# The order of the prologue in a two-layer conditioned linear-attention kernel: bias sums, FiLM product and key moves in other places

### Which function is being tuned?

```
xn = layernorm(x) * g + b
q, k, v = xn @ Wq + bq, xn @ Wk + bk, xn @ Wv + bv          # masked rows: k = -inf, v = 0
q = softmax(q, within a head); k = softmax(k, along the sequence)
y = q @ (k^T v)                                             # per head
scale, shift = split(silu(cond) @ film_W + film_b)          # film_W: 1024 x 1024, one row per sequence
h = layernorm(y) * (1 + scale) + shift
out = x + silu(h) @ film_out_W + film_out_b
```

### What was edited?

Only the order of work in the prologue and in step 0 changes; nothing is computed otherwise, with one exception: the row maxima of Wv come from ScalarE (`weight_abs`) where VectorE took them with one reduction.

- Loads: Wq and Wv follow the first x directly; all four quarters of the FiLM weight go behind the second x, the last one into the buffer of the values (free once the masks are transposed).
- TensorE: ahead of the first keys stand the bias sums of Wq and Wv and no FiLM product; the whole FiLM product stands between queries and values. The four key tiles follow each other.
- The bounds of Wq are made ahead of step 0, and the bound, shift and split of the weights are placed otherwise on VectorE and ScalarE.
- The normalization of the second x comes after the key maxima (VectorE) and after the exponentials of the keys (ScalarE); the moves of the first three key tiles go ahead of half of the second x's moves.
- The bound of the output weight is taken late on VectorE, after the third low half of the keys.

```diff
--- before.py
+++ after.py
@@ -111,7 +111,7 @@
 
         stage = {"yh": yh[:, :, :], "xr": xr[1][:, :, :],
                  "hT": hT[:, :, :, :].rearrange("p a k n -> p (a k n)").bitcast(F32).rearrange("p (k n) -> p k n", k=NC)}
-        quarters = ((stage["yh"], stage["hT"], stage["xr"], stage["yh"]), (raw(1), raw(2), raw(3), raw(1)))
+        quarters = ((stage["yh"], stage["hT"], stage["xr"], vtmp), (raw(1), raw(2), raw(3), raw(1)))
         weights = ((raw(0), raw(1), raw(2), raw(3)), (raw(1), raw(2), raw(3), raw(WK, 0)))
         qrow = qT[:, :, :, :].rearrange("p a k n -> p (a k n)").bitcast(F32).rearrange("p (k n) -> p k n", k=NC)
         brow = ([qrow[0:1, m, :] for m in range(3)], [raw(0)[0:1, m + 1, :] for m in range(3)])
@@ -257,7 +257,7 @@
 
             def load_film(q):
                 if q == 3:
-                    sp.wait_ge(pe_film, 1)
+                    sp.wait_ge(pe_masks, 1)
                 sp.dma_start(quarter(0, q), w[0][4].rearrange("(k p) n -> p k n", p=P)[:, :, 256 * q:256 * q + 256]).then_inc(s_film[0][q], 16)
 
             def load_weight(m):
@@ -271,13 +271,13 @@
             sp.dma_start(gb[0:B, :, :].rearrange("p a n -> p (a n)"), cond).then_inc(s_cond, 16)
             for t in range(NT):
                 sp.dma_start(xin[0][:, t, :], x_rows[0][:, t, :]).then_inc(s_x0[t] if t < NT - 1 else s_x, 16)
+            load_weight(WQ)
+            bias_row(WQ, "bq", s_bc)
             sp.dma_start(vtmp[0:B, 0, :].bitcast(I32), mask0).then_inc(s_small, 16)
             sp.dma_start(vtmp[0:B, 1, :], mask1).then_inc(s_small, 16)
             norm_rows(1, s_rows1)
-            load_film(0)
-            load_film(1)
-            load_weight(WQ)
-            bias_row(WQ, "bq", s_bc)
+            load_weight(WV)
+            bias_row(WV, "bv", s_bv)
 
             def x_move(w, t, side):
                 n0 = count(sp, 4 * w + t + 1)
@@ -372,16 +372,18 @@
 
                 v = u - 1
                 if Bu is None:
-                    for t in range(NT):
-                        x_move(1, t, 1)
-                    load_x(2, 0, *N2)
+                    x_move(1, 0, 1)
+                    x_move(1, 1, 1)
                     load_mask(1, *N)
                     key_move(0, 0)
                     key_move(0, 1)
+                    key_move(0, 2)
+                    x_move(1, 2, 1)
+                    x_move(1, 3, 1)
+                    load_x(2, 0, *N2)
                     query_move(0, 0)
-                    key_move(0, 2)
+                    key_move(0, 3)
                     query_move(0, 1)
-                    key_move(0, 3)
                     query_move(0, 2)
                     query_move(0, 3)
                     store_film_rows(0)
@@ -434,13 +436,11 @@
             for t in range(NT):
                 x_move(0, t, 0)
             sp.dma_start(xin[1][:, :, :], x_rows[1]).then_inc(s_x, 16)
-            load_weight(WV)
-            bias_row(WV, "bv", s_bv)
-            load_film(2)
+            for q in range(4):
+                load_film(q)
+            load_weight(WO)
             sp.wait_ge(pe_pro, 2)
             film_vectors(0)
-            load_film(3)
-            load_weight(WO)
             sp.dma_start(bo[:, :], vec[0]["bo"].rearrange("(a n) -> a n", a=1).to_broadcast((P, D))).then_inc(s_bo, 16)
 
             def plain_step(u):
@@ -568,11 +568,11 @@
                     pool.wait_ge(s_bo, 16)
                     for t in range(NT):
                         residual(0, 0, t)
-                    x_lo(1, 2)
-                    x_lo(1, 3)
                     mask_add(1, 0)
                     value_scales()
                     weight_lo(0, WV)
+                    x_lo(1, 2)
+                    x_lo(1, 3)
                     for t in range(NT):
                         query_norm(t)
                         query_lo(t)
@@ -773,35 +773,35 @@
                         extra[name]()
 
                 if Bu is None:
-                    x_next(0)
-                    x_next(1)
+                    split_weight(0, WQ)
                     key_exp(0)
-                    split_weight(0, WQ)
-                    x_next(2)
-                    x_next(3)
                     key_exp(1)
                     weight_abs(WO)
                     key_exp(2)
                     key_exp(3)
+                    x_next(0)
+                    x_next(1)
+                    query_exp(0)
                     split_weight(0, WV)
                     scale_weight(0, WV)
                     k_hi(0)
-                    query_exp(0)
                     k_hi(1)
-                    film_abs()
                     query_exp(1)
+                    x_next(2)
+                    x_next(3)
                     k_hi(2)
+                    query_exp(2)
+                    k_hi(3)
                     q_hi(0)
-                    k_hi(3)
-                    query_exp(2)
                     q_hi(1)
                     query_exp(3)
                     v_hi(0)
                     v_hi(1)
                     q_hi(2)
+                    q_hi(3)
                     v_hi(2)
+                    film_abs()
                     v_hi(3)
-                    q_hi(3)
                     split_weight(0, WO)
                     scale_weight(0, WO)
                     return
@@ -895,11 +895,12 @@
             nc.scalar.activation(th[0:B, :, :].rearrange("p a n -> p (a n)"), gb[0:B, :, :].rearrange("p a n -> p (a n)"),
                                  ACT.Tanh, scale=0.5).then_inc(act_pro, 1)
             weight_abs(WK)
+            weight_abs(WQ)
             for t in range(NT):
                 x_norm(0, 0, t)
                 x_hi(0, t)
             split_weight(0, WK)
-            weight_abs(WQ)
+            weight_abs(WV)
 
             def film_early(q):
                 act.wait_ge(dve_wlo, 2)
@@ -985,11 +986,7 @@
 
             def row_bound(m):
 
-                if m == WV:
-                    dve.wait_ge(s_w[0][m], 16)
-                    link(nc.vector.tensor_reduce(kam[:, m, :], wraw(0, m), AX.X, ALU.max, apply_absolute_value=True))
-                else:
-                    dve.wait_ge(act_abs, (WK, WQ, WO).index(m) + 1)
+                dve.wait_ge(act_abs, m + 1)
                 if m < WO:
                     g = cols[:, G:G + NC]
                     link(tt(kam[:, m, :], kam[:, m, :], g, ALU.mult))
@@ -1229,48 +1226,55 @@
 
                 if Bu is None:
                     key_max(0)
+                    row_bound(WV)
+                    spread_max(0, WV)
+                    weight_shift(0, WV)
+                    weight_lo(0, WQ)
+                    key_max(1)
+                    key_max(2)
+                    key_max(3)
                     for t in range(NT):
                         x_stats(1, 1, t)
                     x_mean(1)
-                    row_bound(WV)
                     all_masked(0, 0)
-                    weight_shift(0, WQ)
-                    weight_scale(0, WQ)
-                    query_constants(0)
-                    spread_max(0, WV)
-                    weight_lo(0, WQ)
-                    key_max(1)
-                    weight_shift(0, WV)
-                    key_max(2)
-                    key_max(3)
+                    embedding()
+                    value_tables()
+                    query_max(0)
+                    query_shift(0)
+                    key_sum()
                     weight_scale(0, WV)
-                    key_sum()
+                    value_constants(0)
+                    query_max(1)
+                    query_shift(1)
+                    k_lo(0)
+                    k_lo(1)
+                    query_total(0)
+                    query_part(0)
+                    query_factor(0)
+                    query_total(1)
+                    query_max(2)
+                    query_part(1)
+                    query_shift(2)
+                    query_factor(1)
+                    k_lo(2)
                     row_bound(WO)
                     spread_max(0, WO)
-                    value_constants(0)
-                    film_read(0, 0)
-                    film_read(0, 1)
-                    weight_scale(0, WO)
-                    query_max(0)
-                    query_shift(0)
-                    film_rows_first(0)
-                    k_lo(0)
-                    query_after(1)
-                    film_rows_second(0)
-                    spread_max(0, FILM)
-                    k_lo(1)
-                    query_after(2)
-                    k_lo(2)
                     query_after(3)
-                    v_lo(0)
                     k_lo(3)
-                    v_lo(1)
                     query_total(3)
                     query_part(3)
                     query_factor(3)
-                    film_scale(0)
+                    weight_scale(0, WO)
+                    film_read(0, 0)
+                    film_read(0, 1)
+                    film_rows_first(0)
+                    v_lo(0)
```

(46 more changed lines are left out.)

### What did one profiled run look like?

The page is one execution under the profiler, slowest core; times in us unless marked ns, Lnnn a source line. Parts: engine busy times, 40 slices in busy tenths (PEclk is TensorE's granted clock), DMA queues, the critical chain, the costliest instruction groups (busy, mean ns, idle before and its releaser), DMA issues.

```text
span 1616.4 us, 29082 instructions
## 1 busy us (share of the span) xinstructions
PE 1570.9 (97%) x9442; PEld 796.3 (49%) x9442; DVE 1362.5 (84%) x2588; ACT 815.9 (50%) x1460; POOL 1055.3 (65%) x1089
## 2 busy tenths in 40 slices
PE   7899999999999999999999999999999999999998
PEld 3445444555444554455544455455455555545554
DVE  6988787798888889898879887888888888888876
ACT  4664445444454444655546544445555544455532
POOL 3676666567665566667776766666776667667644
PEclk9999999999999999999999999999999999999999
DMA  9546887578765567656768575767666666766556
GB/s 294 113 110 154 206 176 153 117 177 210 146 134 126 144 150 150 134 141 141 160 163 169 112 157 147 159 141 171 137 147 151 156 162 149 149 151 142 122 113 143
DMA packets 598655, 245.66 MB, mean 152 GB/s; under 512 B 544822, under 2 KB 553030, under 8 KB 598556
## 3 DMA queue, kind: packets, MB, share of 16 engines
q1 hardware_dynamic: 591756, 234.98, 64.9%
q10 hardware_dynamic: 6800, 9.44, 1.8%
HBM read 76.44 MB, written 33.69 MB: 68 GB/s over the span
## 4 chain that ended last, share of the span: by engine, by line
PE 64%; DVE 14%; POOL 7%; issue 5%; DMA 5%; SPq 3%; ACT 2%; DVEq 0%; POOLq 0%; ACTq 0%
PE ps L1566 54%; PE ps L1613 4%; PE ps L1633 4%; DVE yh L1152 2%; POOL qf L481 2%; POOL xr L481 1%; POOL qhl L481 1%; DMA hT<-hhl 1%; DMA x_mid<-xr 1%; DVE yh L1210 1%; SPq L309 1%; DVE khl L1218 1%; DVE ybs L1133 1%; PE ps L1538 1%; POOL hhl L481 1%
## 5 line engine op out<-in xcount | busy, mean ns | idle before, releaser
L1566 PE MATMUL ps<-wsp,xT 128*128 128x512 f16 x3072 | 676.9, 379 | 10.6 <-DVE qf L1183 6.0
L1566 PEld LDWEIGHTS ps<-wsp,xT 128*128 128x128 f16 x3072 | 295.8, 98 | 366.4 <-DVE qf L1183 13.8
L1566 PE MATMUL ps<-xT,wsp 128*128 128x512 f16 x1536 | 353.8, 380 | 2.7 <-DMA xT<-khl 2.7
L1566 PE MATMUL ps<-wsp,hT 128*128 128x512 f16 x1536 | 340.3, 379 | 8.1 <-DMA hT<-hhl 7.2
L481 POOL TENSOR_TENSOR xr<-xin,bo 128x512 f32<-128x512 f32 x128 | 159.9, 1281 | 161.0 <-DMA out<-xr 81.4
L481 POOL TENSOR_TENSOR xh<-xh 128x512 f16<-128x512 f32 x126 | 149.6, 1187 | 147.8 <-ACT xh L697 146.9
L1566 PEld LDWEIGHTS ps<-wsp,hT 128*128 128x128 f16 x1536 | 148.5, 98 | 193.9 <-DMA hT<-hhl 18.2
L705 ACT ACTIVATE kf<-kf,nkmax 128x512 f32<-128x512 f32 x128 | 91.6, 716 | 295.1 <-DVE nkmax L1128 295.0
L1566 PEld LDWEIGHTS ps<-xT,wsp 128*128 128x128 f16 x1536 | 146.6, 98 | 163.0 <-issue 5.6
L481 POOL TENSOR_TENSOR qhl<-qf,qhl 128x512 f16<-128x512 f32 x126 | 149.6, 1187 | 95.1 <-ACT qhl L765 95.1
L481 POOL TENSOR_TENSOR qf<-qf,rq 128x512 f32<-128x512 f32 x128 | 181.2, 1415 | 36.8 <-DVE rq L1198 36.8
(11 more groups left out here) (149 smaller groups left out, 2011.4 us busy)
## 6 DMA issues: line engine op xcount, KB each, us to landing
gb<-film_rows SPq DMA_DIRECT2D x32, 512.0 KB, 4.6
x_mid<-xr SPq DMA_DIRECT2D x64, 256.0 KB, 5.0
xin<-x_mid SPq DMA_DIRECT2D x16, 1024.0 KB, 5.4
out<-xr SPq DMA_DIRECT2D x64, 256.0 KB, 4.5
xin<-in_x SPq DMA_DIRECT2D x15, 1024.0 KB, 5.3
madd<-in_mask_BxS_ik SPq DMA_DIRECT2D x16, 256.0 KB, 3.6
wsp<-in_L_cond_W_emb ACTq DMA_DIRECT2D x4, 1024.0 KB, 5.7
madd<-in_mask_BxSx_fk SPq DMA_DIRECT2D x16, 256.0 KB, 3.4
```

Source lines behind the costliest of these rows:

```text
L1566: last = mm(ps[:, into, :], stationary(a, k), moving(b, k), start=(n == 0), stop=(n == 11))
```

### How long did it take before?

| | before |
|---|---|
| median of 3 executions | 1620.52 us (1616.17 to 1620.58) |
| the profiled execution's own time | 1618.59 us |
| its span | 1616.4 us |
| TensorE matmul busy | 1570.9 us (97%) |
| VectorE busy | 1362.5 us (84%) |
| GpSimd busy | 1055.3 us (65%) |
| ScalarE busy | 815.9 us (50%) |
| granted TensorE clock, mean | 0.999 |
| TensorE busy in 0 to 20 / 20 to 40 / 40 to 60 / 60 to 80 us | 13.47 / 17.33 / 18.66 / 16.76 us |
| VectorE busy in the same stretches | 12.03 / 14.90 / 18.53 / 18.22 us |
| DMA share in the same stretches | 0.94 / 1.03 / 0.62 / 0.41 |

### What did the forecast say?

The prediction took TensorE, busy for 97% of the span, to bound the kernel. Its terms summed as 4 - 1 + 3 - 1 = 5 us less, 1615.5 us, range 1610 to 1620.5 us.

### What happened to the run time?

The kernel needs nearly the same time, 0.48% more.

The change made the kernel slower: 1627.7 us (median; 1627.2 to 1629.26) against 1619.3 us (1616.17 to 1620.58). The ratio is 1.0048, 95% interval 1.003 to 1.0067. The forecast was 1615.5 us, within 1610 to 1620.5 us, with a chance of 0.06 for slower by over 0.3%.

What follows compares the result with a forecast made beforehand.

Steps and rivals of the forecast that it cites:

- TensorE bounds; what the prologue saves or loses reaches the end nearly whole: TensorE, busy 97% of the span: its prologue savings or losses before the second unit's keys at 79.87 us reach the end.
- The first part, waits and slow passes ahead of and inside the keys (4 us), less 1 us for a later start: TensorE's first keys: idle time gone and full rate save about 2.5 + 1.5 us, less about 1 us for starting later.
- New waits are likely in one place: the queries: Queries need VectorE's two weight shifts (2.63 us each) and query weight split before the second key maximum; 1 us taken off.
- The 4.6 us of waits should be covered for the most part: Behind the keys, 14.5 us of FiLM work covers TensorE's waits of 1.34, 1.92 and 1.31 us; counted as 3 us saved.
- The size of the forecast gain (5 us): Whole kernel: the sum 4 - 1 + 3 - 1 = 5 us less, giving 1615.5 us.
- The strongest way to the other side: VectorE's longer list ahead of queries and late value halves before first attention hold TensorE 6 to 7 us; 1622 us.

### Why was the prediction wrong?

The main cause of the loss: ScalarE takes the row maxima of the output weight between the second and third key exponential, as it did before, but the change brings the second exponential forward by 10 us (from 48.12 to 38.20 us), and so the point at which the row maxima are due, while the load of that weight, now queued behind all 4 MB of FiLM weight, lands 3.7 us later. ScalarE stood still for 7.39 us until the load landed at 46.4 us, and all that stands behind it in its list or needs its results came late: the key sums and the scale of the value weight, the second x, then GpSimd's residual, mask and low half of the value weight, the query low halves, and the low halves of the values. With only the load moved ahead of the FiLM weight the kernel took 1620.45 us, level with 1619.9 us of before; with only the row maxima moved later in ScalarE's list it took 1620.66 us. Either removes the loss of 8.4 us.

- **"TensorE bounds; what the prologue saves or loses reaches the end nearly whole"** fits this change, but not every order tried. Here the second unit's keys start 8.23 us later, and the profiled spans differ by 8.5 us. With only the row maxima moved later on ScalarE these keys still started 4.92 us later than before, and the kernel took 1620.66 us, level with before.
- **The first part, waits and slow passes ahead of and inside the keys (4 us), less 1 us for a later start**, gave about half of what was forecast. The idle time ahead of the first keys fell from 2.67 to 0 us, and the four key tiles take 10.53 us at the full rate. The keys start at 27.65 us, not at 25 to 26 us: the bias sum of the value weight took 5.30 us for its eight passes, not 3.60 us, and a wait of 0.93 us for the query weight's bound was new ahead of it. With the 7.0 us of the FiLM half counted out that stood ahead of the keys before, TensorE was done with the keys 1.4 us earlier (38.24 against 46.62 us), not 3 us. Much of this is the clock of TensorE: the granted clock was 0.50 from 23 to 25 us, in those passes. In the profiled execution of the kernel with VectorE's low halves of the values moved, whose lists are the same up to there, it stayed at 1.00; the passes took 3.60 us and the keys started at 25.76 us, as forecast.
- **"New waits are likely in one place: the queries" (1 us)** was the wrong place in the changed kernel's profile: the queries follow the keys with no wait (38.24 us). In the execution whose keys started at 25.76 us they did wait, 0.88 us, for VectorE's second key maximum. So the place was not impossible, but it was not where the time went.
- **"The 4.6 us of waits should be covered for the most part" (3 us) is the step that failed.** It gave TensorE 14.5 us of FiLM work to hide VectorE's and GpSimd's chain, and took for granted that this chain runs as early as before. It did not follow ScalarE's list, where the row maxima stand ahead of two exponentials that now come early, and now also ahead of the second x, nor the load that they need, which lands later. In place of 1.6 us left, TensorE waited 4.53 us ahead of the values and 6.65 us ahead of the fourth value tile, and ran the tiles behind these waits 2.9 us slower (9.05 instead of 7.93 us and 4.54 instead of 2.75 us). Without these 14.1 us the second unit's keys would by this sum have started at 74.0 us, 5.9 us earlier than before (an estimate).
- **The size of the forecast gain (5 us)** was near for the order without the stalls, in part by luck. With the load moved, a smaller stall is left, as VectorE makes the FiLM rows ahead of the low halves of the values: TensorE waits 4.55 us for one and 0.73 us for the FiLM bound. With that list also reordered the kernel took 1615.36 us beside 1622.66 us of before, ratio 0.9961. The forecast was 5 us less; this is 6.3 us less (4.4 to 8.4 us), and TensorE starts the second unit's keys 4.24 us earlier. That is not made up as the sum was: up to the queries 1.8 us came instead of 3 (37.85 against 46.62 us, with the same 7.0 us counted out), behind them 2.5 us instead of 3, and the 1 us taken off for the queries did not come.
- **The strongest way to the other side** named late value halves ahead of the first attention, and these did come, but from ScalarE's wait and not from VectorE's longer list ahead of the queries, and at twice the price: where 6 to 7 us were reckoned, waits took 11.2 us and slow tiles 2.9 us. With VectorE's low halves of the values moved ahead of the FiLM rows and ScalarE's wait left in, the kernel took 1623.25 us: by the medians about half of the loss went, and TensorE's wait moved to the FiLM bound (6.63 us).

The trace names other culprits than the one that counts. It puts 4.53 us of TensorE's waiting down to the bound of the output weight, which the change takes late. With that bound early again the kernel took 1627.13 us, no better, and 4.23 us of the wait went over to GpSimd's low half of the value weight, which had come 0.1 us ahead of the bound (67.1 against 67.2 us).

That ScalarE did nothing else while it waited fits the Trainium skill, "TensorE: Matmul & The Clock Gate", section "Architectural detail", by which ScalarE's and VectorE's queues are strictly first in, first out; the trace agrees, with two exponentials ready from 39.5 us and run at 48.87 and 49.58 us. The Trainium skill's "DMA: Bandwidth & Descriptors", section "Queues, rings and completion order", says that each DMA engine takes the descriptors of a ring in order. The loads here fit that: the 1 MB output weight took 13.21 us when it was issued behind the FiLM quarters and 8.0 us ahead of them.

### What carries over to other kernels?

When operations move, follow each one that waits for a load, also one that keeps its place in its list: find its issue and landing in the new order of the loads, see how early the engine now reaches it, and ask what stands behind it. An operation that is needed late, as these row maxima are, belongs behind those that feed the critical chain. Where two releasers come within a fraction of a microsecond, the profile names one; moving that one alone may only hand the wait to the other.

### What did the runs show of the hardware?

TensorE paid for its waits twice. By the stretches of the changed kernel the granted clock was 0.50, the 1.2 GHz level, from 67.2 to 70 us behind the idle 4.53 us (0.97 from 70 to 71 us), and again 0.50 from 83.5 to 87.0 us behind the idle 6.65 us; from 88 to 92 us it was 1.00. Ahead of the keys it was 0.50 from 23 to 25 us, behind short matmuls and a wait of 0.93 us; in the execution of the kernel with the low halves of the values moved, behind the same matmuls and a wait of 0.76 us, it stayed at 1.00. The tiles behind the two long waits took 1.12 and 1.79 us more than at 1.00.

The start of TensorE's second unit is not the only measure of the prologue. The other is GpSimd's low half of the output weight, with which GpSimd's work for the next step begins; the chain of waits runs through it in both kernels. Its timeline, in the kernel before and in the changed one:

```profile
86.25 4.50 POOL L481 TENSOR_TENSOR wsp<-wsp 128x512 f16<-128x512 f32 x4 [3.73 <-ACT wsp L682]
```

```profile
93.74 4.50 POOL L481 TENSOR_TENSOR wsp<-wsp 128x512 f16<-128x512 f32 x4 [9.78 <-ACT wsp L682]
```

How much later than in the kernel before each point comes in the profiled executions (us; minus is earlier):

| kernel | second unit's keys | GpSimd's low half | third unit's attention product | last attention product |
|---|---|---|---|---|
| changed | 8.23 | 7.49 | 7.42 | 8.55 |
| output weight loaded first | 0.69 | -1.05 | -1.12 | 1.76 |
| low halves of the values first on VectorE | 6.88 | 3.66 | 5.17 | 0.46 |
| output weight's bound early | 8.97 | 8.07 | 8.01 | 7.91 |
| row maxima later on ScalarE | 4.92 | 1.97 | 3.00 | 3.21 |
| load first and second stall taken away | -4.24 | -4.44 | -4.54 | -3.85 |

In four of the six the third unit's attention product is as late as GpSimd's low half, within 0.1 us. In the other two, with the low halves first and with the row maxima later, TensorE ran the step without a wait, in 46.80 us, and its own start decides. So GpSimd sets the pace of that step unless TensorE comes later still; the six traces fit this, but no run moved GpSimd's work alone. Behind that step the lag still drifts, by 4.7 us in one trace, and why is open.
